# Turning x on the host and sending the LayerNorm means through DRAM, in a 2048-node graph network

**Trace summary.** The page is one execution under the profiler, slowest core; times in us unless marked ns, Lnnn a source line. Parts: engine busy times, 40 slices in busy tenths (PEclk is TensorE's granted clock), DMA queues, the critical chain, the costliest instruction groups (busy, mean ns, idle before and its releaser), DMA issues.

```text
span 369.4 us, 5069 instructions
## 1 busy us (share of the span) xinstructions
PE 362.8 (98%) x1894; PEld 182.7 (49%) x1896; DVE 168.7 (46%) x380; ACT 158.2 (43%) x197; POOL 44.8 (12%) x90
## 2 busy tenths in 40 slices
PE   7999999999999999999999999999999999999995
PEld 7554555355444444344544444554455555544552
DVE  3688898889432153553452440345462310311112
ACT  2899899951433474546500000142315420411301
POOL 2465844100000000000003001011110000000000
PEclk9999999999999999999999999999999999999999
DMA  7996658314255556435000000000000010000101
GB/s 241 387 334 231 257 206 299 149 30 175 67 213 229 227 210 239 150 123 190 2 0 0 0 0 3 0 2 0 1 0 2 0 59 0 31 27 0 59 0 57
DMA packets 10323, 38.77 MB, mean 105 GB/s; under 512 B 960, under 2 KB 6080, under 8 KB 6336
## 3 DMA queue, kind: packets, MB, share of 16 engines
q1 hardware_dynamic: 10304, 38.51, 29.1%
HBM read 36.41 MB, written 2.10 MB: 104 GB/s over the span
## 4 chain that ended last, share of the span: by engine, by line
PE 83%; ACT 6%; DMA 3%; POOL 3%; DVE 2%; issue 2%; POOLq 0%; DVEq 0%; SPq 0%; ACTq 0%
PE acc L1112 19%; PE acc L1113 19%; PE acc L1114 19%; PE acc L1138 8%; PE acc L1060 4%; PE acc L1143 4%; ACT at_lo L373 3%; DMA ring<-in_adj_t 3%; ACT at_hi L380 3%; PE work L1027 1%; DVE at_lo L627 1%; PE acc L1155 1%; PE work L1316 1%; PE work L1163 1%; PE work L1164 1%
## 5 line engine op out<-in xcount | busy, mean ns | idle before, releaser
L1112 PE MATMUL acc<-at_lo,z_hi 128*128 128x512 f16 (+1 forms) x256 | 97.0, 379 | 0.0
L1113 PE MATMUL acc<-at_hi,z_lo 128*128 128x512 f16 (+1 forms) x256 | 97.0, 379 | 0.0
L1114 PE MATMUL acc<-at_hi,z_hi 128*128 128x512 f16 (+1 forms) x256 | 97.0, 379 | 0.0
L627 DVE SCALAR_TENSOR_TENSOR at_lo<-ring,ascale,at_hi 128x2048 f16<-128x2048 f32 x16 | 37.5, 2348 | 6.8 <-ACT at_hi L380 6.7
L1114 PEld LDWEIGHTS acc<-at_hi,z_hi 128*128 128x128 f16 x256 | 25.0, 98 | 30.2
L1112 PEld LDWEIGHTS acc<-at_lo,z_hi 128*128 128x128 f16 x256 | 25.0, 98 | 27.9 <-issue 0.4
L1113 PEld LDWEIGHTS acc<-at_hi,z_lo 128*128 128x128 f16 x256 | 25.0, 98 | 27.6
L380 ACT ACTIVATE at_hi<-ring,ascale 128x2048 f16<-128x2048 f32 x16 | 31.8, 1993 | 0.8 <-POOL ascale L325 0.7
L1138 PE MATMUL acc<-at_hi,z_hi 128*128 128x512 f16 x128 | 31.2, 380 | 0.0
L429 ACT ACTIVATE ring<-ring 128x2048 f32<-128x2048 f32 x16 | 30.4, 1902 | 0.0
L1060 PE MATMUL acc<-ring,z_lo 128*128 128x512 f32 x64 | 29.4, 597 | 0.4 <-DMA ring<-in_adj_t 0.2
(11 more groups left out here) (234 smaller groups left out, 434.6 us busy)
## 6 DMA issues: line engine op xcount, KB each, us to landing
ring<-in_adj SPq DMA_DIRECT2D x16, 1024.0 KB, 4.8
ring<-in_adj_t SPq DMA_DIRECT2D x15, 1024.0 KB, 4.8
xs<-in_x SPq DMA_DIRECT2D x3, 512.0 KB, 10.7
out<-xs SPq DMA_DIRECT2D x3, 512.0 KB, 3.0
ring<-in_adj_t SPq DMA_DIRECT2D x2, 512.0 KB, 6.0
xs<-in_x SPq DMA_DIRECT2D x2, 256.0 KB, 4.8
w7s<-in_L_gnn_W SPq DMA_DIRECT2D x1, 256.0 KB, 3.0
out<-xs SPq DMA_DIRECT2D x1, 256.0 KB, 2.2
```

What stands on the lines that cost most here:

```text
L627: nc.vector.scalar_tensor_tensor(out=at_lo[:, c, :], in0=ring[:, c % CG, :], scalar=ascale[:, c:c + 1], in1=at_hi[:, c, :], op0=ALU.mult, ...
L1112: nc.tensor.matmul(out_, zh, b, start=first, stop=False)
L1113: nc.tensor.matmul(out_, zl, a, start=False, stop=False)
L1114: return nc.tensor.matmul(out_, zh, a, start=False, stop=last)
```

**Starting point.**

| | before |
|---|---|
| time, median of 3 runs | 371.29 us (370.82 to 371.96) |
| profiled execution, its own time | 371.2 us |
| its span in the profile | 369.4 us |
| busy: PE, VectorE, ScalarE, GpSimd | 98%, 46%, 43%, 12% of the span |
| layer 1 with the loads of adj | until about 83 us of the span |
| TensorE granted clock | 0.999 |

**Reference program.**

```python
h = jnp.maximum(_layernorm(x, axis=-1), 0.0)
# block 1: six layers z = relu(adj @ (z @ W)), beginning with
#   z = relu(adj @ (h @ W1))            W1: 256 x 128
x = x + _L0_gnn_ref(h, adj, W1, W2, W3, W4, W5, W6)
h = jnp.maximum(_layernorm(x, axis=-1), 0.0)
x = x + _L1_gnn_ref(h, adj, W7)         # relu(D^-1/2 (adj + I) D^-1/2 h W7)
```

**Change tried.** For pieces 4 and 5 (blocks 8 to 11 and 12 to 15) x comes in a second time, transposed by the host, straight into `hT` (two loads of 512 KB). The block means, one column of four per piece, are turned on TensorE into four rows, copied to SBUF, stored to a DRAM scratch of 2 KB, and loaded back spread over all 128 partitions. VectorE subtracts them in `hT` and applies the relu there (`less_mean`). For these pieces `centred`, eight 128x128 transpositions and the copy out of PSUM go away. The statistics of the two pieces move ahead in VectorE's program, and `first_z(4)` goes behind `columns(7)`. The other pieces stay as they were.

```diff
+            def load_turned_x(p):
+                a, b = pieces[p]
+                sp.dma_start(hT[:, a:b, :], x_t[:, a:b, :]).then_inc(xt_in[p - 4], 16)
+            def mean_rows_out(p):
+                sp.wait_ge(mean_cast, p - 3)
+                sp.dma_start(mean_rows[p - 4], mean_turned[p - 4]).then_inc(mean_out[p - 4], 16)
+            def mean_rows_in(p):
+                sp.wait_ge(mean_out[p - 4], 16)
+                sp.dma_start(mean_row[p - 4], mean_rows[p - 4].rearrange("c p -> (c p)").unsqueeze(0).to_broadcast(
+                    [P, IT])).then_inc(mean_in[p - 4], 16)
+            load_turned_x(4)
             for c in range(CG, NC):
                 sp.wait_ge(l1_mm, c - CG + 1)
                 sp.wait_ge(a_lo, c - CG + 1)
                 load_columns(c)
+                if c == 5:
+                    load_turned_x(5)
+                if c == 7:
+                    mean_rows_out(4)
+                if c == 8:
+                    mean_rows_in(4)
+                if c == 9:
+                    mean_rows_out(5)
+                if c == 10:
+                    mean_rows_in(5)
...
@@ ScalarE, column_sums @@
+                if NC - 4 <= c < NC - 2:
+                    act.wait_ge(hT_done, c - (NC - 4) + 5)
...
@@ VectorE @@
-            def hT_taken(p):
+            def mean_copy(p):
+                dve.wait_ge(mean_mm, p - 3)
+                nc.vector.tensor_copy(mean_turned[p - 4], work[0:CG, p - 4, 0:P]).then_inc(mean_cast, 1)
+            def less_mean(p):
                 a, b = pieces[p]
-                dve.wait_ge(hT_mm, p + 1)
-                nc.vector.tensor_copy(hT[:, a:b, :], work01[:, 0:(b - a) * D].rearrange(
-                    "p (c f) -> p c f", c=b - a)).then_inc(hT_done, 1)
+                dve.wait_ge(xt_in[p - 4], 16)
+                dve.wait_ge(mean_in[p - 4], 16)
+                h = hT[:, a:b, :]
+                for half in range(2):
+                    at = hT[:, a:b, half * P:(half + 1) * P]
+                    last = nc.vector.tensor_tensor(at, at, mean_row[p - 4].rearrange("p (c n) -> p c n", c=CG),
+                                                   ALU.subtract)
+                step(last)
+                nc.vector.tensor_scalar(h, h, 0.0, None, ALU.max).then_inc(hT_done, 1)
...
             for c in range(NC - 2):
                 if c == 5:
                     diagonals(0)
-                    hT_taken(4)
                 if c == 7:
                     diagonals(1)
-                if c == 9:
-                    hT_taken(5)
+                if c in (6, 8):
+                    less_mean(c // 2 + 1)
...
                 low_halves(c)
                 if c in (6, 10):
                     z1_scaled(c // 4 + 3)
-                if c in (3, 7):
-                    ln_stats(c // 4 + 4)
-                    centred(c // 4 + 4)
+                if c in (2, 4):
+                    ln_stats(c // 2 + 3)
+                if c in (3, 5):
+                    mean_copy(c // 2 + 3)
...
@@ TensorE @@
+            def mean_rows_turned(p):
+                a, b = pieces[p]
+                pe.wait_ge(ln_var, p + 1)
+                pe.wait_ge(hT_done, 4)
+                nc.tensor.transpose(work[0:CG, p - 4, 0:P], mv[:, a:b, 0], eye[:, :]).then_inc(mean_mm, 1)
...
             columns(4)
+            mean_rows_turned(4)
             columns(5)
-            transposes(4)
             columns(6)
+            mean_rows_turned(5)
+            columns(7)
             first_z(4)
-            columns(7)
             row_sums(range(4, 8))
             columns(8)
             tab_rows(0)
             tab_rows(1)
             columns(9)
-            transposes(5)
             columns(10)
             first_z(5)
             columns(11)
```

More of the change, by code:

```diff
@@ L44, with adjacency_net @@
 ONE_BIT = 2.0 ** 23 + 1.0
-def adjacency_net(nc, x, adj, adj_t, w1, w2, w3, w4, w5, w6, w7, out):
+def adjacency_net(nc, x, x_t, adj, adj_t, w1, w2, w3, w4, w5, w6, w7, out):
     N, D = x.shape
@@ L146, in adjacency_net @@
         hT = at_hi[:, :, N - IT:N].bitcast(F32)
+        mean_turned = [t[0:CG, 0, 0:P] for t in h_c]
+        mean_row = [t[:, 1:3, :].rearrange("p c f -> p (c f)") for t in h_c]
+        mean_rows = nc.dram_tensor("mean_rows", (2, CG, P), F32, kind="Internal").ap()
         diag = w7s[:, :, :].bitcast(BF16)
@@ L184, in adjacency_net @@
         left_in = sem("left_in")
+        xt_in = [sem(f"xt_in{k}") for k in range(2)]
+        mean_mm = sem("mean_mm")
+        mean_cast = sem("mean_cast")
+        mean_out = [sem(f"mean_out{k}") for k in range(2)]
+        mean_in = [sem(f"mean_in{k}") for k in range(2)]
         w_first = sem("w_first")
@@ L587, in centred @@
                 a, b = pieces[p]
-                if p >= 4:
-                    dve.wait_ge(hT_mm, p - 1)
                 for c in range(a, b):
@@ L1034, in transposes @@
                     pe.wait_ge(hT_done, p)
-                if p == 5:
-                    pe.wait_ge(tab_ready, 2)
                 for c in range(a, b):
@@ L1089, in tab_rows @@
                 pe.wait_ge(diag_ready, g + 1)
-                pe.wait_ge(hT_done, 5 if g < 2 else 6)
+                pe.wait_ge(mean_cast, 2)
                 if g == 3:
@@ L1359, in _ @@
             very_last_product()
-_INS = ["x", "adj", "adj_t", "L0_gnn_W1", "L0_gnn_W2", "L0_gnn_W3", "L0_gnn_W4", "L0_gnn_W5", "L0_gnn_W6", "L1_gnn_W"]
+_INS = ["x", "x_t", "adj", "adj_t", "L0_gnn_W1", "L0_gnn_W2", "L0_gnn_W3", "L0_gnn_W4", "L0_gnn_W5", "L0_gnn_W6", "L1_gnn_W"]
 def kernel(**inputs):
@@ L1374 @@
     for name in _INS:
-        a = _np.ascontiguousarray(inputs["adj"].T if name == "adj_t" else inputs[name])
+        a = _np.asarray(inputs["adj"].T if name == "adj_t" else inputs["x"].T if name == "x_t" else inputs[name])
+        if name == "x_t":
+            a = a.reshape(-1, P, a.shape[1] // P, P).transpose(1, 2, 0, 3).reshape(P, a.shape[1] // P, -1)
+        a = _np.ascontiguousarray(a)
         arrays[f"in_{name}"] = a
```

**After the run.** Slower: a run takes 1.2% more time than it did.

| | before | after |
|---|---|---|
| time, median of 6 runs each | 371.30 us | 375.73 us (375.22 to 376.07) |
| ratio, 95% interval | | 1.0117 [1.0103, 1.0131] |
| profiled execution, its own time | 371.2 us | 375.23 us |
| span | 369.4 us | 373.2 us |
| mean granted clock | 0.999 (profiled execution) | 0.994 to 0.998 (all six runs) |

The account below looks back on a forecast made before the run. The prediction took block 15's load, which TensorE awaits, as the bound. With engine work gaining nothing, half the round-trip delay of up to 2.9 us gave plus 1.4 us: 372.7 us, range 370.0 to 374.6.

Parts of the forecast that it names:

- What bounds the stage: TensorE's last step in the first 70 us waits for block 15's load, landing at 70.54; only sending it sooner helps.
- the transpositions taken off TensorE: Eight transpositions twice leave TensorE, 1.7 us, and two tiny ones add about 0.2; alone this only lengthens block 15's wait.
- VectorE's work would be about equal: Per piece, 1.14 us centring and 1.23 copy go; about 2.3 for subtractions and relu and 0.2 for mean copy come.
- The terms put at nothing: Extra x loads ahead of block 4 and VectorE's changed order were mentioned, but neither was given a size in the forecast.
- the delay by the round trip: Means queue behind 1 MB blocks, out and back; blocks 12 and 15 load up to 2.9 us later, halved to 1.4.
- also push block 4: The 1 MB of extra x loads delays block 4 in the load queue; no size given.
- only its places move: On VectorE, statistics leave the gap before block 8's low half and less_mean takes it, costing about as much.
- The means through DRAM: Piece 4's spread means come at 42.7 us, wanted at 41, holding back block 6's low half and more by some 2 us.
- Taking half: Half the block 15 delay of up to 2.9 us, since none is left if small transfers pass in 2 us: plus 1.4.

**Why the direction was right and the size was not.**

The main cause of the 4.4 us is that the change puts new things ahead of the 1 MB loads of adj and ahead of the steps that release them, while the work that it takes away was not what the ring waited for. The load of block 4, behind 512 KB of transposed x, took 8.11 us in place of 5.38. TensorE then began block 8's products 4.85 us late, behind a wait for the subtraction of the means, the product with W1 that had been moved there, and a stretch at half clock; this held back ScalarE and with it the last loads. Block 15 landed 3.9 us late. Adding the parts one by one gives the whole:

| kernel | time, us | step |
|---|---|---|
| before | 371.3 | |
| the change with late x loads and no round trip | 372.6 | +1.3 for the rest of the change |
| the same with the early x loads | 374.4 | +1.8 for the early loads |
| the whole change, with dummy matmuls in TensorE's waits | 375.1 | +0.7 for the round trip |
| the whole change | 375.7 | +0.6 for the clock |

The steps depend on the order in which they are taken. With the round trip added before the early loads they are 1.3, then 1.9 for the round trip and 1.2 for the loads, the clock's part within. On the kernel before, the early loads alone cost 2.0 us. Only the first step is clear of the noise by itself: from the second row on, the 95% intervals of neighbouring rows overlap. The sizes of the single steps are rough, and the last one (0.6) is only likely.

**What bounds the stage: right.** The prediction said that all hangs on the landing of block 15, that the transpositions taken off TensorE would only lengthen its wait, and that VectorE's work would be about equal. With the loads late and no round trip TensorE waited 2.7 us in all at blocks 8, 12 and 15, and the time was 1.3 us longer than before. VectorE's subtraction and relu took 1.94 us, for which 2.3 was estimated, against 2.37 us of work taken away.

**The terms put at nothing: the step that failed.** The sum held one term, the delay by the round trip, halved to 1.4 us. The extra x loads were named ("also push block 4") and got no term; they cost 1.2 to 2.0 us, about as much as the round trip. In the trace before, the DMA engines are as good as fully busy from 4 to 28 us, block 4's load landed at 25.8 and ScalarE took it up at once; behind 512 KB it was 28.5, and ScalarE waited 2.83 us (1.5 to 1.9 us in four other kernels with the same early loads). The new order of the work was held to be neutral ("only its places move"), and the kernel with the rest of the change alone was 1.3 us slower. The two together, 3.1 us by the table, are about what lies between the forecast of 1.4 and the measured 4.4.

**The means through DRAM: mechanism right.** The forecast had the spread means of piece 4 at 42.7 us; they came at 44.2, with the chain ahead already late, and at 42.4 where the x loads were put behind blocks 6 and 8. The trip of a 2 KB value took 9 us (out 4.85, back 4.17 us in the run with dummy matmuls in TensorE's waits). Its price was 0.7 to 1.9 us. The Trainium skill, "DMA: Bandwidth & Descriptors", section "Queues, rings and completion order", says that each DMA engine consumes the descriptors of a ring in order; by that rule the 2 KB store, issued right behind a 1 MB load, waits for it, and the trace agrees (4.85 us, against 4.77 for a 1 MB load). No run shows the store with the queue empty.

**Taking half: the reason wrong, the size near by luck.** The delay of block 15 was forecast as up to 2.9 us and then halved, in case small transfers pass quickly in the queue. They did not, and the trace of the kernel before spoke against it: a load of 128 KB issued into the full queue took 9.7 us to land. But 2.9 us was also too much for the round trip, so the halved 1.4 lies inside the 0.7 to 1.9 that it cost. The forecast came out low by what it left out.

**The clock: missing.** TensorE waited 1.36 and 2.10 us within about 7 us, and the granted clock went from full (2.4 GHz) to 0.50 (1.2 GHz) in the window of 48 to 50 us. That cost TensorE 1.8 us on the work behind. With dummy matmuls of the same length in those waits the clock stayed full and TensorE began block 8's products 1.6 us sooner, 1.2 of it by its pace, but only 0.6 us reached the end (375.10 against 375.73 us, intervals overlapping), because ScalarE then waited for GpSimd.

**What stays open.** The 1.3 us of the rest of the change still hold 1 MB of x loads at a later place, the new order of VectorE's and TensorE's programs, and waits of ScalarE for GpSimd's scales that sum to 2.0 us where before they were 0.7. Which of these makes the 1.3 us was not tried apart.

**What to carry to other kernels.**

When a ring of big loads sets the pace, price every byte that goes into the same queue ahead of them: here two loads of 512 KB, one of them ahead of block 4's load, cost 2.0 us with no other change. A small transfer issued behind a big one can take as long as the big one: a 2 KB store behind a 1 MB load took 4.85 us. The load back took another 4.17 us; in the kernel before, a load of 256 KB issued when all blocks were in took 3.0. So a value of 2 KB, sent out and back, paid for two transfers with 9 us. Work taken from an engine that waits for a load anyway gives back nothing, whatever its busy share says (98% here).

**What the runs showed of the hardware.**

- Two waits of TensorE of 1.36 and 2.10 us, with 3.6 us of products between them, were followed by the half clock in the profile (0.50 in 48 to 50 us), and the mean clock was 0.994 to 0.998 in all six runs of the changed kernel. The drop varies from run to run of one kernel. With the x loads put behind blocks 6 and 8 the mean clock was 1.00 in two runs and 0.995 in two, and those took 1.3 us longer. With the early x loads alone on the kernel before it was 0.994 in two of ten, and those took some 2 us longer. The traces of these two kernels are of runs at full clock, with waits of 2.27 and 0.41 us in the one and 1.20 us in the other; what TensorE did in the slower ones is not recorded.
- GpSimd operations on 128 x 1 elements, 0.19 to 0.21 us by themselves, took about 2.2 us when they fell on one of VectorE's low halves. In the run without the round trip one took from 44.72 to 46.91 us beside a low half from 44.51 to 46.86, and the next, behind it, 0.19 us. The kernel before has such cases too (2.27 us from 59.01 on), and ScalarE waited 0.36 and 0.31 us for scales there; in the runs after, single waits reached 1.1 to 2.4 us. Why they grew was not tested. The Trainium skill, "SBUF — State Buffer", section "Who interferes with whom", says that a VectorE instruction with two inputs in SBUF contends with a GpSimd instruction that reads SBUF. The low half has two such inputs, and the trace agrees.
